# Moving the first batch's attention projections into the phase before, and pairing the score matmuls by row halves

## What was changed

In the first phase the q, k and v projections of the first sequence are computed in the last step, between the sums, through the two projection banks; ScalarE evacuates all twelve, and also does the norm's last shift. The results lie where the first phase's input weights lay. The loads at the start are in another order (first sequence and the first half of the first weights ahead, decay constants and the second sequence later), and the copy of the context tokens goes from ScalarE to VectorE. In the second phase `scores` takes a pair of heads and alternates between their row halves, 0 to 63 and 64 to 127, each into its own bank, with four score banks; transposes and attend have one bank each. The order of the loop is new: the second sequence's projections stand beside heads 4 to 15, the context work beside heads 16 to 30 in another order, and the second norm's square, deviation and shift of the first sequence come after the last head.

```diff
+def heads_of_first(big):
+
+    n = INNER * S // P
+    return (big[:, 0:n].rearrange("p (a s) -> p a s", s=S), big[:, n:2 * n].rearrange("p (a s) -> p a s", s=S),
+            big[:, 2 * n:3 * n].rearrange("p (t e) -> p t e", e=INNER))
...
+        ip = big[:, 0:L * 2 * DI].rearrange("p (l e) -> p l e", e=2 * DI)
+        cw = big[:, L * 2 * DI:].rearrange("p (l k e) -> p l k e", k=DC, e=DI)
+        q0, k0, v0 = heads_of_first(big)
...
-            sp.dma_start(H[:, :, SC:T], dram["xT"]).then_inc(x_in, 16)
-            for dst, src in ((ones[:], dram["ones"]), (ch[:], dram["ch"]), (A[:], dram["al"])):
+            sp.dma_start(H[:, 0, SC:T], dram["xT"][:, 0]).then_inc(x_in[0], 16)
+            for dst, src in ((ones[:], dram["ones"]), (ch[:], dram["ch"])):
                 sp.dma_start(dst, src).then_inc(small_in, 16)
+            sp.dma_start(ip[:, 0, 0:DI], dram["ip"][0][:, 0:DI]).then_inc(front_in[0], 16)
+            sp.dma_start(cw[:, 0], dram["cw"](0)).then_inc(front_in[0], 16)
+            sp.dma_start(ip[:, 0, DI:], dram["ip"][0][:, DI:]).then_inc(z_in, 16)
...
-            front_weights(0)
             proj_weights(0)
+            sp.dma_start(A[:], dram["al"]).then_inc(a_in, 16)
...
             def fin_square(j):
                 if j == 0:
-                    act.wait_ge(h_updated, STEPS - 1)
+                    act.wait_ge(out_done, STEPS - 1)
                 else:
                     act.wait_ge(fin_xc, 1)
-                nc.scalar.activation(fsq, fxc if j else H[:, fb, SC:T], ACT.Square).then_inc(fin_sq, 1)
+                nc.scalar.activation(fsq, fxc if j else psP[1][:, SC:T], ACT.Square).then_inc(fin_sq, 1)
+
+            def fin_out():
+                act.wait_ge(fin_scaled, 1)
+                nc.scalar.activation(XN[:, fb], fxc, ACT.Identity, bias=vec[:, V_B:V_B + 1]).then_inc(fin_xn, 1)
+
+            def heads_out(n):
+                act.wait_ge(heads_done, n + 1)
+                src = psP[n % 2][:]
+                if n < 4:
+                    nc.scalar.activation(q0[:, 2 * n:2 * n + 2, :].rearrange("p a s -> p (a s)"), src, ACT.Copy,
+                                         scale=QSCALE).then_inc(heads_evac, 1)
+                elif n < 8:
+                    nc.scalar.activation(k0[:, 2 * n - 8:2 * n - 6, :].rearrange("p a s -> p (a s)"), src,
+                                         ACT.Copy).then_inc(heads_evac, 1)
+                else:
+                    nc.scalar.activation(v0[:, (n - 8) // 2, n % 2 * BANK:(n % 2 + 1) * BANK], src,
+                                         ACT.Copy).then_inc(heads_evac, 1)
...
+                rstd(f)
                 decay(U, 4)
                 drive_input(U, 1)
-                if f < STEPS:
-                    front_out(f)
-                else:
-                    residual(U - 1)
-                    fin_square(0)
-                    fin_deviation(0)
-                    fin_square(1)
-                    fin_deviation(1)
+                front_out(f)
                 decay(U, 10)
                 decay(U, 11)
-                if f < STEPS:
-                    drive_input(f, 0)
-                    decay(f, 0)
-                    decay(f, 1)
+                drive_input(f, 0)
+                decay(f, 0)
+                decay(f, 1)
+            for i in (3, 5, 6, 2, 7):
+                decay(STEPS - 1, i)
+            fin_square(0)
+            residual(STEPS - 2)
+            decay(STEPS - 1, 8)
+            fin_deviation(0)
+            decay(STEPS - 1, 4)
+            drive_input(STEPS - 1, 1)
+            decay(STEPS - 1, 9)
+            fin_square(1)
+            fin_deviation(1)
+            decay(STEPS - 1, 11)
+            fin_out()
+            for n in range(4):
+                heads_out(n)
+            decay(STEPS - 1, 10)
+            for n in range(4, NQKV):
+                heads_out(n)
             residual(STEPS - 1)
...
                                                ALU.mult).then_inc(fin_scaled, 1)
-                dve.wait_ge(fin_scaled, 1)
-                nc.vector.tensor_scalar(XN[:, fb], fxc, vec[:, V_B:V_B + 1], None, ALU.add)
-
-
-            dve.wait_ge(small_in, 16 * 3)
+
+            dve.wait_ge(pre_mm, 2)
+            nc.vector.tensor_copy(H[:, :, 0:SC], psP[1][:, 0:B * SC].rearrange("p (b t) -> p b t", t=SC)
+                                  ).then_inc(pre_act, 1)
+            dve.wait_ge(small_in, 16 * 2)
             dve.wait_ge(front_in[0], 16 * 2)
...
                 scan(U, 3)
                 if f < STEPS:
                     normalise(f)
+                else:
+                    fin_norm()
                 drive(U, 5)
                 scan(U, 4)
                 if f == STEPS:
-                    fin_norm()
+                    fin_centre()
                 scan(U, 5)
                 drive(U, 6)
+                drive(U, 7)
                 if f == STEPS:
-                    fin_centre()
-                drive(U, 7)
+                    fin_scale()
                 scan(U, 6)
                 scan(U, 7)
                 if f == STEPS:
                     gate(U, 0)
-                    fin_scale()
                 drive(U, 8)
...
                     if U == STEPS - 1:
-                        pe.wait_ge(fin_ln, 2)
+                        pe.wait_ge(heads_evac, NQKV)
                     nc.tensor.matmul(psP[1][:, t0:T], eye[:], seq(U)[:, t0:], start=True, stop=False)
...
                 else:
                     pe.wait_ge(fin_sq, 1 + j // 2)
                 nc.tensor.matmul(fsum, ones[:], X[:, fb] if j == 1 else fsq, start=True, stop=True).then_inc(fin_sum, 1)
+
+            def project(n):
+
+                if n < 2:
+                    pe.wait_ge(fin_xn, 1)
+                else:
+                    pe.wait_ge(heads_evac, n - 1)
+                if n < 8:
+                    w = (wq, wk)[n // 4]
+                    for i in range(2):
+                        c = (n % 4 * 2 + i) * P
+                        last = nc.tensor.matmul(psP[n % 2][:, i * S:(i + 1) * S], w[:, c:c + P], XN[:, fb],
+                                                start=True, stop=True)
+                else:
+                    t, half = (n - 8) // 2, n % 2
+                    last = nc.tensor.matmul(psP[n % 2][:], XN[:, fb, t * P:(t + 1) * P],
+                                            wv[:, half * BANK:(half + 1) * BANK], start=True, stop=True)
+                last.then_inc(heads_done, 1)
...
-                    keep_busy(2)
+                    if f < STEPS:
+                        keep_busy(2)
                     out_proj(U - 1, 1)
                 if f < STEPS:
...
                     dt_proj(f, 1)
+                    for i in range(3, NP - 2):
+                        reduce(U, i)
                 else:
                     fin_sums(0)
+                    reduce(U, 0)
+                    fin_sums(1)
                     reduce(U, 1)
-                    fin_sums(1)
-                    reduce(U, 2)
                     fin_sums(2)
-                for i in range(3, NP - 2):
-                    reduce(U, i)
+                    for i in range(2, NG):
+                        reduce(U, i)
+                    project(0)
+                    project(1)
+                    project(2)
+                    for g in range(NG - 2):
+                        reduce(U, NG + g)
+                        project(2 * g + 3)
+                        project(2 * g + 4)
+            project(NQKV - 1)
             reduce(STEPS - 1, NP - 2)
             reduce(STEPS - 1, NP - 1)
             out_proj(STEPS - 1, 0)
...
-        bS, bT, bO = ([bank(f"{n}{i}") for i in range(2)] for n in "STO")
+        bS = [bank(f"S{i}") for i in range(4)]
+        bT, bO = [bank("T0"), bS[2]], [bank("O0"), bS[3]]
...
-            def scores(h):
-                b, p2, lo = h // HEADS, h % HEADS // 2, h % 2 * DH
-                if h >= 2:
-
-                    pe.wait_ge(exp_done, h - 1)
-                if h % HEADS == 0:
-                    pe.wait_ge(q_evac, b * 4 + 4)
-                    pe.wait_ge(kv_evac, b * 8 + 8)
+            def scores(J):
+
+                b, p2 = J // PAIRS, J % PAIRS
+                if J >= 2:
+
+                    pe.wait_ge(exp_done, 2 * J - 2)
+                if J == PAIRS:
+                    pe.wait_ge(q_evac, 4)
+                    pe.wait_ge(kv_evac, 4)
                 for t in range(QT):
-                    last = nc.tensor.matmul(bS[h % 2][:, t * S:(t + 1) * S], q[lo:lo + DH, b % 2, p2, t * P:(t + 1) * P],
-                                            k[lo:lo + DH, b % 2, p2, :], start=True, stop=True)
-                last.then_inc(s_done, 1)
+                    for e in range(2):
+                        lo = e * DH
+                        last = nc.tensor.matmul(bS[(2 * J + e) % 4][:, t * S:(t + 1) * S],
+                                                q[b][lo:lo + DH, p2, t * P:(t + 1) * P],
```

(238 more changed lines are left out.)

71 lines of the change are left out of this document (26 added, 45 removed).

## What the kernel has to compute

```python
p = silu(ctx @ pre_w1) @ pre_w2
h = concatenate([p, x], axis=1)                  # 64 + 256 tokens, 128 channels
for l in range(4):
    h = h + mamba_block(rmsnorm(h, norm_w[l]), ...)
    # in: xz = n @ ip.T ; conv of 4 taps ; silu ; x_proj ; dt = softplus
    # for each of 256 channels x 16 states: h = exp(dt*A)*h + dt*B*u ; y = sum_s C*h
x = rmsnorm(h[:, 64:], final_norm_w)             # 256 tokens x 128
...
def _attn(xq, xc, Wq, Wk, Wv, Wo, bo):           # 16 heads of 64
    q, k, v = (xq @ Wq), (xc @ Wk), (xc @ Wv)
    scores = einsum('bnhd,bshd->bhns', q, k) * 64 ** -0.5
    attn = softmax(scores, axis=-1)
    return einsum('bhns,bshd->bnhd', attn, v) @ Wo + bo
x = _attn(_ln(x), _ln(x), ...1) + x              # self, 256 x 256 scores a head
x = _attn(_ln(x), context, ...2) + x             # cross, 256 x 64 scores a head
x = geglu(_ln(x)) + x
```

## Baseline

| | |
|---|---|
| device time, median of 3 runs (lowest to highest) | 465.44 us (464.92 to 465.49) |
| profiled execution: its own time, span of its slowest core | 467.78 us, 466.0 us |
| busy in the span: TensorE, VectorE, GpSimd, ScalarE | 403.3, 351.4, 297.3, 268.9 us |
| last step of the first phase, 285 to 300 us: TensorE, VectorE, ScalarE, GpSimd busy | 7.34, 14.29, 2.02, 9.21 us; granted TensorE clock 0.80 |
| 340 to 360 us, heads: TensorE, VectorE, ScalarE, GpSimd busy | 20.00, 13.46, 8.55, 7.73 us |
| 360 to 380 us: TensorE busy | 18.40 us, granted clock 0.74 |
| one head: exponentials and sum read on ScalarE | 2 x (473 + 205) ns |
| one head: division on GpSimd, copy of the transposes and reciprocal on VectorE | 1047, 684, 157 ns |
| one group of 512 projected columns: TensorE until its next work, copy by ScalarE | 0.96 us, 594 ns |
| copy of a pair's attend result on ScalarE | 387 ns |
| end of the first phase: shift of the first norm (XN<-xn) on VectorE | 2.19 us, from 287.64 us |

### Profiler output for the unedited kernel

The page is one execution under the profiler, slowest core; times in us unless marked ns, Lnnn a source line. Parts: engine busy times, 40 slices in busy tenths (PEclk is TensorE's granted clock), DMA queues, the critical chain, the costliest instruction groups (busy, mean ns, idle before and its releaser), DMA issues. The chain is left out here.

```text
span 466.0 us, 5305 instructions; the slowest of 8 cores (458.7 to 466.0 us)
## 1 busy us (share of the span) xinstructions
PE 403.3 (87%) x1656; PEld 263.9 (57%) x1656; DVE 351.4 (75%) x380; ACT 268.9 (58%) x624; POOL 297.3 (64%) x192
## 2 busy tenths in 40 slices
PE   7704999999999999999999866598999899998786
PEld 3303565565566566556666744474655666666475
DVE  0139999999999999999999989635566445667724
ACT  4478398586695784894894851143534423635324
POOL 0258999899999999999997985501334223332110
PEclk9955999999999999999999899799999879999989
DMA  6499195394685870951953910060000000000000
GB/s 139 137 193 273 17 280 174 88 287 164 178 241 217 201 255 7 246 202 19 215 177 79 291 40 0 0 197 30 0 0 2 1 0 1 1 1 0 2 0 23
DMA packets 22195, 51.05 MB, mean 110 GB/s; under 512 B 3060, under 2 KB 10968, under 8 KB 22168
## 3 DMA queue, kind: packets, MB, share of 16 engines
q1 hardware_dynamic: 22168, 50.72, 39.1%
HBM read 50.13 MB, written 0.59 MB: 109 GB/s over the span
## 5 line engine op out<-in xcount | busy, mean ns | idle before, releaser
L246 POOL TENSOR_TENSOR hs<-hs,Cb 128x960 f32<-128x960 f32 (+1 forms) x96 | 180.5, 1906 | 20.6 <-DVE hs L487 18.9
L641 PE MATMUL psY<-hs,eye 128*128 128x320 f32 (+1 forms) x512 | 144.0, 432 | 7.5 <-POOL hs L246 7.5
L487 DVE TENSOR_TENSOR_SCAN hs<-dA,psB 128x960 f32<-128x960 f32 (+1 forms) x72 | 130.4, 1838 | 0.1
L641 PEld LDWEIGHTS psY<-hs,eye 128*128 128x128 f32 x512 | 99.7, 197 | 46.4 <-POOL hs L246 9.7
L386 ACT ACTIVATE dA<-dt,A 128x319 f32<-128x319 f32 x184 | 85.7, 547 | 0.0
L467 DVE TENSOR_TENSOR psB<-Bb,psV 128x960 f32<-128x960 f32 (+1 forms) x72 | 70.1, 1002 | 18.2 <-DMA Bb<-bc_rows 17.8
L836 POOL TENSOR_TENSOR pr<-pr,rinv 128x512 f32<-128x512 f32 x32 | 33.5, 1047 | 73.9 <-DVE rinv L1311 73.9
L234 POOL TENSOR_TENSOR dB<-Bb,dtu 128x960 f32<-128x960 f32 x24 | 53.4, 2227 | 5.2 <-DMA Bb<-bc_rows 5.2
L487 DVE TENSOR_TENSOR_SCAN hs<-psB,dB 128x960 f32<-128x960 f32 x24 | 51.6, 2151 | 4.7 <-ACT psB L386 4.1
L1172 ACT ACTIVATE pr<-at_S,nmax 128x256 f32<-128x256 f32 x64 | 29.7, 473 | 27.2 <-DVE nmax L1305 27.2
L907 PE MATMUL at_S<-k,q 64*128 64x256 f32 x128 | 36.8, 418 | 3.2 <-ACT pr L1172 2.3
(11 more groups left out here) (167 smaller groups left out, 522.7 us busy)
## 6 DMA issues: line engine op xcount, KB each, us to landing
Bb<-bc_rows SPq DMA_DIRECT2D x40, 480.0 KB, 6.7
Cb<-bc_rows SPq DMA_DIRECT2D x30, 480.0 KB, 10.4
Cb<-bc_rows SPq DMA_DIRECT2D x10, 384.0 KB, 9.5
cw<-in_cw SPq DMA_DIRECT2D x4, 512.0 KB, 8.7
Bb<-bc_rows SPq DMA_DIRECT2D x8, 160.0 KB, 8.2
ip<-in_ip SPq DMA_DIRECT2D x4, 256.0 KB, 7.6
wq<-in_wq SPq DMA_DIRECT2D x2, 512.0 KB, 10.2
wo<-in_wo SPq DMA_DIRECT2D x2, 512.0 KB, 11.0
```

Source lines behind the costliest of these rows:

```text
L246: nc.gpsimd.tensor_tensor(hs[:, r, 0:n, t0:], hs[:, r, 0:n, t0:], Cb[:, U % 2, n0:n0 + n, t0:], ALU.mult).then_inc(z_done, 1)
L487: nc.vector.tensor_tensor_scan(hs[:, (U * NP + i) % HRING, 0:n].rearrange("p n t -> p (n t)"), decays, drive, 0.0, ALU.mult, ALU.add).then ...
L641: last = nc.tensor.matmul(psY[:, t0:T], eye[:], hs[:, (U * NP + i) % HRING, m, t0:], start=False, stop=(n0 + m == NS - 1))
```

## Expected

The prediction took TensorE to bound the self-attention. From 465.4 us it took 27.5 for the loop, added 2 for the tail, took 1 for the first weights, giving 439, and added 2 for clock dips: 441 us, range 433 to 451.

## Timing with the edit

The edit saved 5.7% of the run time.

The changed kernel takes 438.92 us (median of 4 runs, 438.71 to 439.06), against 465.26 us before: the ratio is 0.9426, with a 95% interval of 0.9387 to 0.9464. It is 26.3 us faster. In some executions the cores of one die show a lower granted clock and the time is longer, so the times here are medians of the others: two executions of the run with the pairs apart, three or more of each other run.

What follows compares the result with a forecast made beforehand.

Steps and rivals of the forecast that it cites:

- TensorE bounds the self-attention: Second phase: TensorE's queue is nearly gapless from the first projection at 304.90 us to the context scores at 413.56 us.
- Two row halves overlap, so a pair of heads saves 1.06 us: Self-attention scores: a pair of heads needs 1.06 instead of 2.12 us; 16 pairs give 17 us on TensorE.
- Moving the projections gains 13 us: First batch's projections move into the first phase's last step, whose end stays because a 2.19 us VectorE operation goes to ScalarE.
- Heads: four at 1.9 us, twelve with a projection at 2.6, 36 us for the last sixteen, with filling and draining 80 us: Second phase's loop: time per head alone or beside a projection, sixteen heads with 10 us of context work, 80 us in all.
- Clock dips, 2 us: Whole kernel: 2 us added for clock dips like the one at 369 us.
- The end of the loop at 386 us: Second phase's loop starts at 305.5 us and ends at 386, not 413.56: 27.5 us earlier.
- The tail loses 2 us: After the loop: the second norm's square, deviation and shift now follow the last head, costing 2 us.
- The first weights load earlier, 1 us: Start of the kernel: the earlier first weights give 1 us.
- The rival: Evacuations and projections pile up for 19 us, single banks hold the heads at 95 us: 473 us; slower had chance 0.03.

Runs made afterwards that it cites:

- the run with the pairs apart: The changed kernel, but from the third pair on the second head's scores are issued after the next transposes: 458.36 and 461.36 us.
- nearly identical kernel timed beside them: The changed kernel with a pair's four score matmuls ordered head 0, head 0, head 1, head 1 instead of alternating: 440.49 us.

## Looking back

### Why the prediction was right: what gave the 26 us

The main cause is that the score matmuls of two heads, which use rows 0 to 63 and 64 to 127 of TensorE, now stand next to each other and run together. A pair costs 1.06 us instead of 2.12. With the second head's scores moved behind the next transposes and everything else as changed, a pair beside projections steps at 6.13 instead of 5.07 us, the heads take 102.4 instead of 85.2 us, and the kernel 459.9 us. The second cause is the first sequence's twelve projections, which stood ahead of all scores for 13.55 us; with them put back there the kernel took 449.8 us. Both compare with 438.92 us for the changed kernel, and with 440.49 for the nearly identical kernel timed beside them.

What the heads gained from before to after is less than the overlap is worth: 95.1 to 85.2 us, 9.9 us. The new loop without the overlap takes 102.4 us, 7.3 more than the old loop. Three norm matmuls that stood between the projections before and stand in the loop now are about 1.3 us of that, by 0.43 us each. The rest was not taken apart: the order of the side work, the single banks and the halved clock at the start are all in it, and no run has the old loop with the overlap.

**TensorE bounds the self-attention.** The prediction read this from its nearly gapless queue, and it held. Taking the overlap from 14 pairs, 14.8 us of TensorE time, cost the heads 17.2 us. The part with the context work lost 4.7 us for its 6.4; the excess lies at the start of the loop, where the halved clock lasted longer.

**Two row halves overlap, so a pair of heads saves 1.06 us.** Right, to the hundredth. The prediction took it from another matmul group of the kernel before, whose halves start within 10 ns. It tied the overlap to alternating; that was not needed. In block order (two matmuls of one head, then two of the other) a pair took 1.07 us too. The trace before had shown it once, at the only place where two heads stood together:

```profile
318.45 1.14 PE L907 MATMUL at_S<-k,q 64*128 64x256 f32 x8 [0.88 <-DVE v L1301]
319.52 1.13 PE L891 MATMUL at_R<-XN,wq 128*128 128x256 f32 x4
```

Eight records, two heads in block order, and the next work 1.07 us later. What had kept heads 2 to 31 from this was the work placed between them. The Trainium skill, "TensorE: Matmul & The Clock Gate", section "Part 3: Packing small matmuls — row/col tiling", describes matmuls at different row positions of the array as running concurrently, and says that weight loads overlap running matmuls only where their row groups differ; it names no order of the instructions. The traces agree (1.06 and 1.07 us for a pair in either order).

**Moving the projections gains 13 us, since what they cost the first phase comes back through the shift moved to ScalarE.** Right in kind, and both sizes were low: the prediction put each at about 2.2 us. The projections lengthen the last step by 3.3 us (33.8 to 34.1 us, against 30.5 to 30.8 with them put back), because the last sums queue behind three of them and VectorE waits 6.62 us for its last gate. That TensorE was idle for half of the stretch did not help, since the idle time lay elsewhere in its queue. What paid for it was not the shift alone but the places of all the norm operations on VectorE. With the projections, these places and the shift put back the step lasted 34.5 us in the median of the cores, 3.8 us more than without the last two, and the kernel took 453.8 us instead of 449.8. Together the two moves are thus worth 13.3 us, against the 440.49 us of the kernel timed beside them. The trace before, on one core, shows where VectorE had lost its time between the first gate and the next drive:

```profile
281.29 1.80 POOL L246 TENSOR_TENSOR hs<-hs,Cb 128x768 f32<-128x768 f32 x1 [0.24 <-DVE hs L487]
281.44 1.93 DVE L503 SCALAR_TENSOR_TENSOR xn<-xn,vec,rs 128x256 f32<-128x256 f32 x1
283.05 2.39 POOL L234 TENSOR_TENSOR dB<-Bb,dtu 128x960 f32<-128x960 f32 x1
283.41 2.18 DVE L506 TENSOR_SCALAR XN<-xn,vec 128x256 f32<-128x256 f32 x1
285.51 2.21 DVE L467 TENSOR_TENSOR psB<-Bb,psV 128x960 f32<-128x960 f32 x2
```

Each of the two small operations ends 0.1 to 0.3 us after the GpSimd multiply that runs beside it; from the start of the first to the next drive it is 4.07 us. The scaling takes 0.47 us where GpSimd is idle.

**Heads: four at 1.9 us, twelve with a projection at 2.6, 36 us for the last sixteen, with filling and draining 80 us.** With a projection beside them a pair takes 5.07 us, 2.53 a head: right. Later pairs step at 3.2 to 4.1 us without the context matmuls between them, 1.6 to 2.0 a head: right too. But the loop took 85.2 us, and no single term holds the 5 us. From the first score to the first projection it is 14.8 us (299.96 to 314.78), 2 more than the 7.6 of four heads and the whole 5.2 left for filling and draining. From there to the first context keys (346.88) it is 32.1 us against 31.2. From there to the context scores it is 38.3 us against 36; with the prediction's own 1.9 us a head and 10 us of context work the sixteen heads would be 40.4, so the 36 was low by its own figures. In the filling the first heads have nothing beside them: TensorE waits 2.92 us for GpSimd at 305.71 and 1.04 at 311.56, and in between its granted clock falls to half. The same eight score records take 2.04 us instead of 1.14 there; by the starts of the instructions the lower clock cost 1.6 us. Two cores kept their full clock there, and their loops took 83.9 us.

**Clock dips, 2 us.** This was a guess, and the dip is worth more than it says. Before, seven cores had a stretch of half clock near 369 us. The one that had none (granted 1.00 in 316 to 406 us) went through the heads in 90.3 us, the slowest core in 95.1; after the change these two cores took 85.4 and 85.2. So about half of the 9.9 us gained in the heads is the old loop's dip, which the new one does not have (granted 1.00 from 313 to 383 us on the six cores read); it has the shorter one while it fills, on six of the eight cores. Why the old loop dipped there on some cores and not on all stays open.

**The end of the loop at 386 us.** It came at 385.17, and that is partly luck: the loop was some 5 us longer than forecast, and on this core the second phase started 4.9 us earlier than before, where at most the 1 us of the weights was forecast. Of the 4.9 us, 3.9 were there at VectorE's first drive already, and its last step was 0.2 us shorter. On six other cores the last step became 2.0 to 2.6 us shorter.

**The tail loses 2 us.** Wrong: it gained 0.4. The second norm's last shift, after the last head, is done at 384.16 us, while TensorE attends until 385.17 us; the context scores never waited for it:

```profile
383.81 0.35 DVE L1359 TENSOR_SCALAR XN<-xc,vec 128x256 f32<-128x256 f32 x1
384.15 1.08 PE L1000 MATMUL at_O<-prT,v 128*64 128x256 f32 x8 [0.48 <-ACT oT L1251]
```

**The first weights load earlier, 1 us.** About right by the traces, but not tested alone: VectorE's first drive starts at 25.7 to 31.2 us before and at 25.7 to 27.3 after, 0.6 us less in the median of the cores, and 3.9 us less on the slowest one. Whether the new order of the loads or chance took away the late start of that core is open.

**The rival: the projections pile up at the first phase's end for 19 us, and single transpose and output banks hold the heads at today's pace.** Both parts fell. The projections cost the last step 3.3 us. From 300 to 386 us TensorE waits 1.1 us in all for the transposes' copy, and 1.5 us for the output's; for GpSimd's division it waits 5.6 us, 4.0 of them in the filling:

```profile
PE at_T L986 <- POOL pr L909: 5.6, 5, 2.9
PE at_O L1000 <- ACT oT L1251: 1.5, 3, 0.5
PE at_T L986 <- DVE prT L1384: 1.1, 2, 0.8
```

(Columns: us in total, times, longest.) By undoing, the overlap is worth 19.4 us and the move of the projections with the norm operations 13.3. That is 32.7 us where 26.3 were gained; the rest of the change must cost about 6, which fits the 7.3 us by which the new loop without the overlap is longer than the old one.

### What to carry to other kernels

Matmuls that use half of TensorE's rows should stand next to each other in its queue, whatever their order inside the pair. In every run here each half had its own PSUM bank. The transposes of one head, 128 rows high, between the two halves were enough to take the overlap away. Idle time of an engine in a stretch is room only if it lies where the moved work must sit in the queue, so look at what stands behind that work (here the last sums of a phase). A loop that is emptied of side work at its start pays in waits and in TensorE's clock, here 4.0 and 1.6 us. Keeping some side work for its first iterations may save that; no run tried it. And undo each part of a change by itself: the parts can be worth more than the whole, and then something else in the change costs time.

### What the runs showed of the hardware

- Two matmuls of 256 columns on one row half took 1.06 us of TensorE; four, on both halves and in either order, 1.06 to 1.07 us.
- A 128x256 VectorE operation on SBUF took 0.47 us with GpSimd idle and 1.93 us beside a GpSimd multiply, ending just after it; a shift of the same size took 0.36 us after the multiply's end and 2.18 us beside one. The Trainium skill, "GPSIMD Engine Reference", section "1. Specifications", states that GpSimd's SBUF interfaces are shared with VectorE and lists operations with two SBUF inputs, or in a two-port mode, as the ones that contend. The first operation has two SBUF inputs and agrees; whether the shift, which has one, ran in a two-port mode no run here shows.
- After a wait of 2.92 us TensorE did the same scores in 2.04 us that it had done in 1.14 us; the granted clock was 0.66 in 305 to 310 us and 1.00 in the 5 us before.
